# A scan over 12 layers: the bf16 parts of B and C rows split in PSUM, 14 shared tiles, fills in odd slots, another order of quarters

## The edit

The B, C and dt rows are split into bf16 parts differently. Before, GpSimd subtracted the first part from the rows in SBUF, and then the second part. Now TensorE adds minus the part to the rows in their PSUM bank, by a matmul with minus the identity, and ScalarE copies the next part from the bank; so the bank is held until the last part is out, and the dt projection comes after it. Two more tiles are shared (14 for 12). The fills, the skip terms and the transposes back go to odd slots, and an even slot adds one tile at most. The quarters of the 64 tiles go through the directions 1, 0, 0, 1 instead of 0, 1, 0, 1, and the waits for direction 0 move from tile 0 to tile 16. The weights of the mean are one column, broadcast.

```diff
-    SHARED = (7, 11, 15, 21, 25, 29, 35, 39, 45, 49, 57, 61)
-    B_AHEAD, V_AHEAD = 7, 6
+    SHARED = (7, 11, 15, 19, 23, 27, 31, 35, 39, 43, 47, 55, 59, 63)
+    B_AHEAD, V_AHEAD = 5, 5
...
-    FIRST = 10
+    FIRST = 12
...
+    QUARTER_DIR = (1, 0, 0, 1)
     MEAN_AT, CENTRE_AT, SQUARE_AT = (-3, -3), (-2, 0), (-1, 1)
-    VAR_AT, RSTD_AT, NORM_AT = (1, 2), (3, 3), (5, 7)
-    PROJ_AT, XP_AT = (9, 11, 11, 15), (9, 10, 15, 19)
-    CONV_AT = ((19, 21, 23, 25), (25, 25, 29, 31))
-    CONV_OUT_AT = ((19, 23, 24, 24), (27, 27, 30, 30))
-    XS_LOG_AT, XS_AT = ((24, 25), (31, 32)), (28, 34)
-    DBC_AT, DBC_OUT_AT = ((32, 36), (43, 44)), ((35, 37), (44, 45))
-    DTP_AT, DTP_OUT_AT = ((36, 37, 39, 39), (46, 49, 51, 52)), ((37, 38, 40, 40), (46, 51, 51, 51))
-    HI_AT, REST_AT, MID_AT, PARTS_AT = (39, 45), (41, 52), (41, 54), (43, 53)
-    DELTA_LOG_AT, DELTA_AT, U_AT = ((40, 40), (52, 55)), (43, 54), (53, 58)
+    VAR_AT, RSTD_AT, NORM_AT = (1, 3), (2, 4), (5, 7)
+    PROJ_AT, XP_AT = (11, 11, 13, 15), (11, 11, 13, 15)
+    CONV_AT = ((17, 17, 19, 21), (21, 23, 23, 25))
+    CONV_OUT_AT = ((17, 17, 19, 21), (21, 23, 23, 25))
+    XS_LOG_AT, XS_AT = ((22, 22), (26, 27)), (24, 29)
+    DBC_AT, DBC_OUT_AT = ((29, 29), (43, 43)), ((29, 29), (43, 43))
+    HI_AT, REST_AT, MID_AT, LOW_AT, PARTS_AT = (30, 46), (31, 47), (31, 47), (33, 49), (33, 49)
+    DTP_AT, DTP_OUT_AT = ((35, 35, 37, 37), (51, 51, 53, 53)), ((35, 35, 37, 37), (51, 51, 53, 53))
+    DELTA_LOG_AT, DELTA_AT, U_AT = ((38, 39), (54, 55)), (41, 57), (50, 62)
     DIAG_AT, A_STEP_AT = 14, 14
-    GATE_AT = 34
+    GATE_AT = 28
     LOADX_AT = 54
 
     W_AT, RAW_AT = 54, -6
 
 
-    COPY_AT, BACK_AT, FINISH_AT, OUT_AT = (36, 4), (41, 6), (42, 7), (46, 9)
-    SKIPS = {12: (0, 0, 0), 13: (0, 0, 1), 16: (0, 1, 0), 17: (0, 1, 1),
-             47: (1, 0, 0), 48: (1, 0, 1), 50: (1, 1, 0), 53: (1, 1, 1)}
+    COPY_AT, BACK_AT, FINISH_AT, OUT_AT = (36, 4), (39, 7), (41, 9), (45, 11)
+    SKIPS = {13: (0, 0, 0), 15: (0, 0, 1), 19: (0, 1, 0), 27: (0, 1, 1),
+             41: (1, 0, 0), 49: (1, 0, 1), 55: (1, 1, 0), 57: (1, 1, 1)}
...
-        mean_w = sb("mean_w", [P, P])
+        mean_w = sb("mean_w", [P, 1])
         select = sb("select", [P, NS], BF16)
+        minus = sb("minus", [P, P], BF16)
...
+            nc.gpsimd.affine_select(out=minus[:], in_=minus[:], compare_op=ALU.not_equal, fill=-1.0,
+                                    base=0, pattern=[[-1, P]], channel_multiplier=1).then_inc(consts_ready, 1)
...
                 if k == SHARED[0]:
+                    pool.wait_ge(u_ready, it * 2 + 1)
+                if k == next(t for t in SHARED if t >= NS):
                     pool.wait_ge(u_ready, it * 2 + 2)
...
-                    ps = parts_of(d, s)
-                    if k == REST_AT[j]:
-                        pool.wait_ge(hi_ready, n * 2 + (j + 1))
-                        pool.wait_ge(dtp_ready, n * (2 * FILLS) + (j + 1) * FILLS)
-                        pool.wait_ge(c_stored, n * 32 + 16 * (j + 1))
-                        rows = slice(0, 3 * BC)
-                        nc.gpsimd.tensor_tensor(dbc[rows, :], dbc[rows, :], ps[rows, :],
-                                                ALU.subtract).then_inc(rest_ready, 1)
-                    if k == PARTS_AT[j]:
-                        pool.wait_ge(mid_ready, n * 2 + (j + 1))
-                        rows = slice(0, BC)
-                        nc.gpsimd.tensor_tensor(ps[rows, :], dbc[rows, :], ps[rows, :],
-                                                ALU.subtract).then_inc(parts_ready, 1)
...
                     act.wait_ge(a_ready, it + 1)
-                    for j in range(DIRS):
-                        act.wait_ge(delta_ready[j], it * 16 + 16)
+                if k in (0, NS):
+                    act.wait_ge(delta_ready[k // NS], it * 16 + 16)
...
-                            act.wait_ge(parts_ready, n * 2 + j)
+                            act.wait_ge(dtp_ready, n * (2 * FILLS) + j * FILLS)
...
-                        nc.scalar.copy(ps[rows, :], dbc[rows, :]).then_inc(mid_ready, 1)
+                        nc.scalar.copy(ps[rows, :], banks[rows, :]).then_inc(mid_ready, 1)
+                    if k == PARTS_AT[j]:
+                        act.wait_ge(low_ready, n * 2 + (j + 1))
+                        rows = slice(0, BC)
+                        nc.scalar.copy(ps[rows, :], banks[rows, :]).then_inc(parts_ready, 1)
...
-                d, n = (k // NS) % DIRS, k % NS
-                if k == 0:
-                    pe.wait_ge(parts_ready, it * 2 + 2)
+                d, n = QUARTER_DIR[k // NS], k % NS
+                if k in (0, NS):
+                    pe.wait_ge(parts_ready, it * 2 + (1 + k // NS))
...
+            def subtract_part(ps, done):
+                for h in range(NH):
+                    mm = pe.matmul(bank[h][:], minus[:], ps[:, half(h)], start=False, stop=True,
+                                   skip_group_check=True)
+                mm.then_inc(done, 1)
...
+                    if k == REST_AT[j]:
+                        pe.wait_ge(hi_ready, n * 2 + (j + 1))
+                        subtract_part(parts_of(d, s), rest_ready)
+                    if k == LOW_AT[j]:
+                        pe.wait_ge(mid_ready, n * 2 + (j + 1))
+                        subtract_part(parts_of(d, s), low_ready)
...
                         if k == DTP_AT[j][i]:
-                            pe.wait_ge(dbc_out, n * 4 + (2 * j + 1 + (i if i < 2 else h)))
+                            if i == 0:
+                                pe.wait_ge(parts_ready, n * 2 + (j + 1))
...
-                while (at <= k - LAG and len(now) < 2
+                while (at <= k - LAG and len(now) < 1 + k % 2
...
-                c, d = k // HALF_TILES, (k // NS) % DIRS
-                if k == 0:
-                    dve.wait_ge(u_ready, it * 2 + 2)
+                c, d = k // HALF_TILES, QUARTER_DIR[k // NS]
+                if k in (0, NS):
+                    dve.wait_ge(u_ready, it * 2 + (1 + k // NS))
```

More of the change, by code:

```diff
@@ L191, in conv_seq_kernel @@
         mid_ready = sem("mid_ready")
+        low_ready = sem("low_ready")
         parts_ready = sem("parts_ready")
@@ L317, in load_b @@
             def load_b(it, k, s):
-                d, n, i = (k // NS) % DIRS, k % NS, SHARED.index(k)
+                d, n, i = QUARTER_DIR[k // NS], k % NS, SHARED.index(k)
                 sp.wait_ge(h_ready, tiles(it, max((SHARED[i - NV] + 1) if i >= NV else (SHARED[i - NV] + 1 - TILES), -SEED)))
@@ L369, in _ @@
             nc.gpsimd.memset(select[:], 0.0).then_inc(consts_clear, 1)
+            nc.gpsimd.memset(minus[:], 0.0).then_inc(consts_clear, 1)
             nc.gpsimd.memset(raw_dtp[:], 0.0).then_inc(consts_ready, 1)
@@ L372, in _ @@
             nc.gpsimd.memset(eps[:], EPS).then_inc(consts_ready, 1)
-            pool.wait_ge(consts_clear, 2)
+            pool.wait_ge(consts_clear, 3)
             nc.gpsimd.affine_select(out=ident[:], in_=ident[:], compare_op=ALU.not_equal, fill=1.0,
                                     base=0, pattern=[[-1, P]], channel_multiplier=1).then_inc(consts_ready, 1)
+            nc.gpsimd.affine_select(out=minus[:], in_=minus[:], compare_op=ALU.not_equal, fill=-1.0,
+                                    base=0, pattern=[[-1, P]], channel_multiplier=1).then_inc(consts_ready, 1)
             for part in range(3):
-                pool.wait_ge(consts_clear, 2 + part)
+                pool.wait_ge(consts_clear, 3 + part)
                 nc.gpsimd.affine_select(out=select[:], in_=select[:], compare_op=ALU.not_equal, fill=1.0,
@@ L380, in _ @@
                                         channel_multiplier=1).then_inc(consts_clear, 1)
-            pool.wait_ge(consts_clear, 5)
+            pool.wait_ge(consts_clear, 6)
             pool.sem_inc(consts_ready, 1)
@@ L493, in _ @@
             act.sem_inc(da_ready, SEED)
-            act.wait_ge(consts_ready, 5)
+            act.wait_ge(consts_ready, 6)
             def load_square(j, one):
@@ L554, in tile_exp @@
             def tile_exp(it, k, s):
-                c, d, n = k // HALF_TILES, (k // NS) % DIRS, k % NS
+                c, d, n = k // HALF_TILES, QUARTER_DIR[k // NS], k % NS
                 if k == 0:
                     act.wait_ge(a_ready, it + 1)
-                    for j in range(DIRS):
-                        act.wait_ge(delta_ready[j], it * 16 + 16)
+                if k in (0, NS):
+                    act.wait_ge(delta_ready[k // NS], it * 16 + 16)
                 if k in SHARED:
@@ L702, in _ @@
             pe.sem_inc(summed, SEED)
-            pe.wait_ge(consts_ready, 5)
+            pe.wait_ge(consts_ready, 6)
             def weights(part, layer, n):
@@ L795, in prepare @@
                             pe.wait_ge(gated, (n - 2) * DT + 1)
-                        over_channels(bank[h], lambda c: mean_w[:], pre, h).then_inc(mean_ready, 1)
```

(5 more changed lines are left out.)

## What the kernel has to compute

```python
def _ssm(x, dbc_w, dtp_w, dtp_b, A_log, Dp):
    A = -jnp.exp(A_log)
    dbc = jnp.einsum('bld,ed->ble', x, dbc_w)
    delta, Bm, Cm = jnp.split(dbc, [DT_RANK, DT_RANK + D_STATE], axis=-1)
    delta = jax.nn.softplus(jnp.einsum('blr,dr->bld', delta, dtp_w) + dtp_b)
    dA = jnp.exp(delta[..., None] * A)
    dBu = delta[..., None] * Bm[:, :, None, :] * x[..., None]
    ...
        h = dA_t * h + dBu_t
        y = jnp.einsum('bdn,bn->bd', h, C_t)
    ...
    return y + x * Dp

def _block(x, p):
    ...
    xn = (x - mu) / jnp.sqrt(var + LN_EPS) * ln_g + ln_b
    xp = jnp.einsum('bld,ed->ble', xn, pw) + pb
    z = jax.nn.silu(xp)
    xf = jax.nn.softplus(jnp.einsum('bld,ed->ble', xp, cfw) + cfb)
    x1 = _ssm(xf, dbcw, dtpw, dtpb, alog, dp)
    xr = xp[:, ::-1, :]
    xb = jax.nn.softplus(jnp.einsum('bld,ed->ble', xr, cbw) + cbb)
    x2 = _ssm(xb, dbcw, dtpw, dtpb, alog, dp)[:, ::-1, :]
    return x1 * z + x2 * z + skip
```

## Baseline

| | before |
|---|---|
| time, median of 3 runs | 20549.0 us (20538.54 to 20569.3) |
| profiled execution, span | 20542.6 us |
| VectorE (DVE) busy | 19680.9 us, 96% |
| GpSimd (POOL) busy | 19549.3 us, 95% |
| TensorE (PE) busy | 14080.1 us, 69% |
| ScalarE (ACT) busy | 11757.2 us, 57% |

### Its profile

One profiled execution on the slowest core, in us unless ns is written; L12 is line 12 of the kernel. 1 busy time (PEld: TensorE's weight loads), 2 busy tenths in 40 slices (PEclk: granted clock), 3 DMA queues, 4 the chain that ended last, 5 costly groups with the idle time before them and its releaser, 6 DMA issues.

```text
span 20542.6 us, 252482 instructions
## 1 busy us (share of the span) xinstructions
PE 14080.1 (69%) x74979; PEld 9711.5 (47%) x76320; DVE 19680.9 (96%) x11520; ACT 11757.2 (57%) x12601; POOL 19549.3 (95%) x8658
## 2 busy tenths in 40 slices
PE   6676666666666666666666666666666666666666
PEld 4444444444444444444444444444444444444444
DVE  7999999999999999999999999999999999999999
ACT  5555555655556555555655556555565555556554
POOL 7999999999999999999999999999999999999999
PEclk9999999999999999999999999999999999999998
DMA  6666776767667677676767767677676676667676
GB/s 204 217 219 220 221 219 216 223 219 225 216 217 225 215 221 219 217 222 218 222 216 220 221 216 220 219 221 220 220 225 214 222 219 218 221 218 224 218 222 202
DMA packets 1214199, 4494.45 MB, mean 219 GB/s; under 512 B 161408, under 2 KB 172160, under 8 KB 1163392
## 3 DMA queue, kind: packets, MB, share of 16 engines
q1 hardware_dynamic: 1078912, 3934.73, 55.8%
q0 software_dynamic: 82944, 503.35, 12.6%
q10 hardware_dynamic: 50688, 36.88, 0.7%
HBM read 3945.94 MB, written 134.22 MB: 199 GB/s over the span
## 4 chain that ended last, share of the span: by engine, by line
issue 41%; DVE 31%; PE 18%; ACT 7%; DVEq 1%; ACTq 1%; POOL 1%; DMA 0%; POOLq 0%
DVE tile L922 21%; DVE bv L906 8%; PE bank L784 6%; PE y L757 6%; PE bv L747 4%; ACT tile L567 3%; DVE w L937 1%; ACT bv L567 1%; ACT tmp L575 1%; PE bank L778 1%; ACT delta L572 1%; ACT pre L575 1%; PE bank L837 0%; POOL tile L388 0%; DVE z L929 0%
## 5 line engine op out<-in xcount | busy, mean ns | idle before, releaser
L388 POOL TENSOR_TENSOR tile<-tile,c 128x1024 f32<-128x1024 f32 x6144 | 14694.6, 2520 | 895.5 <-DVE tile L922 549.7
L922 DVE TENSOR_TENSOR_SCAN tile<-tile,bv 128x1024 f32<-128x1024 f32 x4992 | 11203.3, 2274 | 183.2 <-ACT tile L567 47.9
L747 PE MATMUL bv<-parts,select 128*128 128x512 bf16 x8643 | 2956.1, 413 | 6043.1 <-DVE tile L922 5985.1
L757 PE MATMUL y<-ident,tile 128*128 128x128 f32 x49152 | 6994.3, 294 | 52.3 <-issue 50.1
L757 PEld LDWEIGHTS y<-ident,tile 128*128 128x128 f32 x49152 | 6420.6, 154 | 1270.6 <-issue 408.8
L906 DVE TENSOR_TENSOR bv<-u,bv 128x1024 f32<-128x1024 f32 x4992 | 5951.9, 1214 | 537.5 <-PE bv L747 515.9
L567 ACT ACTIVATE tile<-delta,a_step 128x1024 f32<-128x1024 f32 x4992 | 5540.3, 1143 | 846.0 <-PE y L757 522.3
L747 PEld LDWEIGHTS bv<-parts,select 128*128 128x128 bf16 x9984 | 702.9, 101 | 7744.3 <-DVE tile L922 7334.6
L567 ACT ACTIVATE bv<-delta,a_step 128x1024 f32<-128x1024 f32 x1152 | 1287.2, 1117 | 3703.9 <-DVE tile L922 3703.6
L398 POOL TENSOR_TENSOR v<-u,v 128x1024 f32<-128x1024 f32 x1152 | 2853.3, 2477 | 0.0
L922 DVE TENSOR_TENSOR_SCAN tile<-bv,v 128x1024 f32<-128x1024 f32 x1152 | 2608.6, 2264 | 0.0
(11 more groups left out here) (71 smaller groups left out, 10382.8 us busy)
## 6 DMA issues: line engine op xcount, KB each, us to landing
c<-c_rows SPq DMA_DIRECT2D x6144, 512.0 KB, 4.8
v<-c_rows SPq DMA_DIRECT2D x1152, 512.0 KB, 5.2
w<-pre POOLq DMA_DIRECT2D x96, 1024.0 KB, 12.1
xf<-tmp POOLq DMA_DIRECT2D x96, 1024.0 KB, 11.0
delta<-pre POOLq DMA_DIRECT2D x96, 1024.0 KB, 8.0
delta<-tmp POOLq DMA_DIRECT2D x96, 1024.0 KB, 10.1
pre<-out_dram SPq DMA_DIRECT2D x88, 1024.0 KB, 7.2
out_dram<-z POOLq DMA_DIRECT2D x96, 512.0 KB, 10.3
```

The lines of the kernel that those rows point to most:

```text
L388: nc.gpsimd.tensor_tensor(tile_of(k)[:], tile_of(k)[:], c_sb[k % NC][:], ALU.mult).then_inc(p_ready, 1)
L747: mm = pe.matmul(bv[k % 2][:, half(h)], select[:, n:n + 1].to_broadcast([P, P]), parts_of(d, s)[:, half(h)], start=True, stop=True)
L757: mm = pe.matmul(y[:, chunk(q)], tile_of(k)[:, chunk(q)], ident[:], is_transpose=True, start=(k % HALF_TILES == 0 and q % (CHUNKS // NH) = ...
L922: nc.vector.tensor_tensor_scan(h, a, b, 0.0, ALU.mult, ALU.add).then_inc(h_ready, 1)
```

## Timing with the edit

The edit saved 3.0% of the run time.

The kernel after takes 19941.2 us (median of 4, 19925.0 to 19951.0), before it took 20559.2 us beside it. The ratio is 0.9701, 95% interval 0.9687 to 0.9715: 618 us less, 6.4 us in each of the 96 passes.

What follows compares the result with a forecast made beforehand. It took VectorE to set the pace: 2.4 us less multiplication and 3.9 us less waiting for B copies per sample make 6.3 us, 605 us over 96 samples, so 19940 us, range 19720 to 20200.

Steps and rivals of the forecast that it cites:

- VectorE sets the pace: Whole kernel: VectorE stands still almost only ahead of the multiplication by B (105.1 us) and the scan (37.1 us) in 4000 us.
- two multiplications of 1.21 us per pass: On VectorE: the change takes these two multiplications away from it per sample, 2.4 us.
- 70% of the wait for the B copy goes: VectorE ahead of the multiplication by B: of 5.6 us waited per sample, nearly all on TensorE's copy, 3.9 us should go.
- The wait stands because transposes and a fill of 3.5 us lie between two B copies: TensorE: eight transposes (1.71 us) and four fill matmuls (1.78 us) outlast the 2.27 us scan; odd slots give about 4.7 us.
- The double fills beside a shared tile keep the rest: TensorE's slots with double fills beside a shared tile: they keep what remains of the B copy wait after 70% goes.
- GpSimd ends 3.6 us lighter per pass and follows: GpSimd, 95% full: gains two multiplications of 2.48 us, loses four subtractions of 2.13 us, and should keep up.
- The rival, TensorE held by ScalarE four times per pass: dt projection behind the PSUM chain: TensorE waits 2.4 us each time, old waits kept, about 21240 us; chance of slower 0.07.

## Afterwards

### Why the prediction was right, and where its steps were not

The main cause of the measured gain is the schedule: with the new slots (fills in odd ones), the limit on added tiles and the new order of quarters alone, VectorE and GpSimd carrying what they carried before, the kernel took 20125.7 us, 428 of the 618 us, and VectorE's wait ahead of the multiplication by B fell from 537.5 to 112.9 us. Within the schedule the odd slots count for most of what was tried apart: the kernel after with the same steps in even slots took 21722.9 us, and with the old order of quarters 20570.5 us. The other 185 us (the kernel before differed by 5 us between the two sets of runs) come from two more shared tiles and the split in PSUM, and only from both together: 14 tiles with the split on GpSimd took 20394.3 us, 12 tiles with the split in PSUM 20190.7 us.

- *VectorE sets the pace.* Right. The kernel after with two tiles given back to VectorE took 250 us more, while GpSimd was 416 us lighter. The predicted term, two multiplications of 1.21 us per pass, 233 us, showed as 231.9 us less in the multiplications and 225.4 us less busy time of VectorE in all.
- *70% of the wait for the B copy goes, 3.9 us per pass, 374 us.* Too small for that wait: the idle time ahead of the multiplication by B lost 418.6 us (78%). For VectorE's idle time as a whole, 384.2 us less, the term came close only because two others were left out of the sum. The idle time ahead of all scans rose by 64.4 us (183.2 to 247.6), because ScalarE's 13 loads at each layer's boundary now hold up the scan of a shared tile: VectorE waited 94.5 us right behind them, and 47.9 us for an ordinary tile's scan before. And the wait for the y that TensorE transposes back fell by 31.6 us (37.6 to 6.0). That the total of 19940 us came within 2 us of the measured time is luck: these errors nearly cancelled, and the kernel before took 10 us more beside the kernel after than in the median that the sum started from.
- *The wait stands because transposes and a fill of 3.5 us lie between two B copies.* Right in the slot, half right in the length. With the same steps, and those of ScalarE and GpSimd that hang on them, one slot later and so in even slots, the kernel took 21722.9 us and the wait was 2023.1 us, so the slot is what hides the work. But the 1.71 us that the prediction took for eight transposes was no ordinary time. In the kernel before, TensorE had just waited 3.15 us for VectorE, and in the 5 us that followed the granted clock was 0.74; at 10007.25 us, 44 us earlier, the chain has 0.87 us for eight. And not every wait before came from an even slot. On TensorE's timeline of the kernel before:

```profile
10177.59 1.91 PE L757 MATMUL y<-ident,tile 128*128 128x128 f32 x16
10182.11 3.62 PE L784 MATMUL bank<-z,wt 128*128 128x512 f32 x4 [2.62 <-ACT z L594]
10185.85 0.38 PE L747 MATMUL bv<-parts,select 128*128 128x512 bf16 x1
```

  Here a fill in an odd slot waited 2.62 us for ScalarE, then ran at a granted clock of 0.57 (10182 to 10186 us), 3.62 us for four matmuls in place of 1.88, and VectorE waited 1.30 us. The schedule after leaves a slot between the last bias copy of the projection and the first convolution, and in the stretch from 8000 to 12000 us, where TensorE had waited 38.3 us in such places, no wait of this kind is left.
- *The double fills beside a shared tile keep the rest.* Not so where it was looked at: a double fill and sixteen transposes, 7.7 us at a granted clock of 0.63, cost VectorE 0.25 us. What is left of the wait for the B copy is 308 short waits, 102.9 us in all and 1.6 us at most.
- *GpSimd ends 3.6 us lighter per pass and follows.* Right, 392 us or 4.1 us per pass, and it was needed. With the split put back on GpSimd and 14 tiles kept, GpSimd was busy 19962.5 us and the time 20394.3 us.
- *The rival, TensorE held by ScalarE four times per pass in the chain of fill, copies and subtractions in PSUM, 21240 us.* TensorE does wait there, as its line of the waits after in the stretch from 8000 to 12000 us says (us in total, times, longest):

```profile
PE bank L782 <- ACT parts L629: 49.9, 20, 2.6
```

  That is 2.5 us once per pass and not four times. Where it was looked at, near 10133 us, the next B copy came less than 1 us later and VectorE did not wait for it.
- *The order of quarters* was not weighed at all. With the old order and everything else as after, the kernel took 20570.5 us: VectorE waited 645.2 us for u of direction 0, the product of delta and x that GpSimd makes last. In this schedule the new order is what lets the second direction's steps stand in the late odd slots.

### What to carry to other kernels

Where an in-order engine feeds a paced one through two buffers, look at which half of the pair its side work stands in: here it was nearly free where the next copy came due after two multiplications and a scan, and paid where it came due after a scan alone, and more was paid where the late engine's clock had dropped. Moving work onto an engine that is 95% full paid only when as much left it: here each half alone lost, 269 and 65 us, and both together gained 185 us. A loop's boundary is part of the schedule too: two slots later it cost 93 us. When a predicted total fits, check the terms: the books of busy and idle time of the pacing engine, group by group, show whether errors cancelled.

### What the runs showed of the hardware

- The granted clock of TensorE fell after some waits of 2.5 to 3 us. With the fills in even slots, after 2.49 us without work, the stretch from 10023 to 10027 us had 0.61 of 2.4 GHz, between the levels of 1.2 and 2.4 GHz; in the kernel before, after 2.62 us, it was 0.57. Not every such wait did this: in the kernel after, behind 2.64 us without work, the stretch from 10022 to 10026 us had 1.00. Two windows of the kernel after, ahead of and in a stretch of sixteen transposes and eight matmuls:

```profile
10000.00:10008.00 8.00, 3.54 (x25) 2.49 (x24) 8.00 (x6) 2.06 (x2) 8.00 (x5) 0.93 0.69 193
10008.00:10016.00 8.00, 8.00 (x25) 5.36 (x26) 7.90 (x5) 4.27 (x4) 8.00 (x4) 0.63 0.95 252
```

  At the end of the first window TensorE waited 2.96 us; in the second it worked all the time, and got 0.63 after 0.93; from 10016 to 10021 us it had 1.00 again. The Trainium skill, "TensorE: Matmul & The Clock Gate", section "Part 1: The HAM clock gate", says that the throttled state is the default and that activity releases it; the trace agrees in that the clock of 0.63 follows the wait of 2.96 us, and 1.00 those 8 us of work.
- The same GpSimd product of 128x1024 f32 took 2409 ns on average with two shared tiles fewer, 2486 ns after, 2520 ns before and 2538 ns with the split back on GpSimd. It was shortest where GpSimd was least busy of the four (93%) and longest where it was fullest (98%), but before (95%) and after (96%) do not fit that order, and the cause stays open.
- Thirteen small loads occupied ScalarE's queue for 7.2 us in the kernel after (10067.97 to 10075.16), about 0.55 us each, and the same thirteen for 12.0 us at one boundary of the kernel before (10364.83 to 10376.80).
